# First feed forward, its weight loads and the second attention's query preparation put in another order

## What was changed

Loads: WuqT and WukT count on a semaphore of their own, so do WuvT and Wo2, and these two are issued behind the first two expert chunks; the other nine stay on `attn2_loaded`. TensorE waits for WuqT and WukT alone before the query products, computes 12 of 16 heads ahead of the turn of the first hidden tile (8 before), has the kv latent rows before the second turn, and has idle products in three places (5, 3 and 3) in place of one (10). ScalarE casts two chunks (three before) ahead of the hidden moves and moves both halves of `Aq` before the second hidden tile. GpSimd takes the inverse root of the first attention ahead of all low parts, and then five chunks (three and three before) ahead of the next root. VectorE makes `Aqr` and the rope rows of `Aq` ahead of the feed forward's residual. In the second attention only the first four pairs have a rope fill; for pairs 4 to 7 VectorE multiplies swapped 32-row pieces of the own fill by the sine, two more operations on 32 x 512 a pair, which read PSUM at other rows than they write. The reads of fills 4 and 5 lie in rounds 0 and 1. ScalarE loads the table of Exp first and casts pairs 2 and 3 before the exponentials of the first quad.

```diff
...
 START = {"moe1": 4, "moe2": 5, "moe3": AHEAD}
-EARLY_SPLIT = 3
+EARLY_SPLIT = 2
 SPLIT_AHEAD = 5
...
 IDLE = {"ffn0": (5, 22), "moe1": (1, 6), "attn2": (3, 13), "moe2": (3, 13), "moe3": (3, 13), "attn3": (3, 18),
-        "moe4": (3, 10), "hidden rows": (5, 10), "first scores": (0, 11), "routing": (6, 10)}
+        "moe4": (3, 10), "hidden gates": (5, 5), "hidden rows": (5, 3), "hidden turned": (5, 3), "first scores": (0, 11), "routing": (6, 10)}
 ROUTED = {n: i for i, n in enumerate(("moe1", "moe2", "moe4"))}
...
-FILLS = {0: (("own", 4, 4), ("own", 5, 5)), 1: (("rope", 2, 7),), 2: (("own", 6, 7),), 3: (("own", 7, 7),), 4: (("rope", 3, 7),)}
+FILLS = {0: (("own", 4, 4), ("own", 5, 5)), 2: (("own", 6, 7),), 3: (("own", 7, 7),)}
+FILL_READS = {0: (("own", 4, 4),), 1: (("own", 5, 5),), 2: (("own", 6, 7),), 3: (("own", 7, 7),)}
+TURNED_ROPE = 4
 FIRST_FILLS = (("own", 0, 4), ("rope", 0, 7), ("own", 1, 5), ("own", 2, 2), ("own", 3, 3), ("rope", 1, 6))
...
         Wkvc, Wdq, Wkr = sb("Wkvc", [P, KD, KVC]), sb("Wdq", [P, KD, QC]), sb("Wkr", [KVC, R2])
-        absorbed = arena("absorbed", 12 * 1024)
-        Aq, Aqr = absorbed([QC, H2, P]), absorbed([QC, H2, R2])
+        absorbed = arena("absorbed", 10 * 1024)
+        Aq, Aqr = absorbed([QC, H2, P]), absorbed([QC, 2 * TURNED_ROPE, R2])
         owners2 = absorbed([P, 32, MOES["moe2"]["F"]], BF16, at=0)
...
             load(seg[:, :], "seg", "tokens_loaded")
-            for dst, n in ((WuqT, "WuqT"), (WukT, "WukT"), (WuvT, "WuvT"), (Wqr, "Wqr"), (Wkvc[:, :, :], "Wkvc"),
-                           (Wdq[:, :, :], "Wdq"), (Wkr[:, :], "Wkr"), (qcos[:, :], "qcos"), (qsin[:, :], "qsin"),
-                           (kcos, "kcos"), (ksin, "ksin"), (kidx[:, :], "kidx"), (Wo2, "Wo2")):
+            for dst, n in ((WuqT, "WuqT"), (WukT, "WukT")):
+                load(dst, n, "query_weights_loaded")
+            for dst, n in ((Wqr, "Wqr"), (Wkvc[:, :, :], "Wkvc"), (Wdq[:, :, :], "Wdq"), (Wkr[:, :], "Wkr"),
+                           (qcos[:, :], "qcos"), (qsin[:, :], "qsin"), (kcos, "kcos"), (ksin, "ksin"),
+                           (kidx[:, :], "kidx")):
                 load(dst, n, "attn2_loaded")
...
-            for n in range(RAW + SPLIT):
+            for n in range(EARLY_SPLIT):
+                load_chunk(n)
+            for dst, n in ((WuvT, "WuvT"), (Wo2, "Wo2")):
+                load(dst, n, "output_weights_loaded")
+            for n in range(EARLY_SPLIT, RAW + SPLIT):
                 load_chunk(n)
...
             inverse_root("ffn0")
-            pool.wait_ge(sem("Ak_ready"), 1)
-            low_parts(range(EARLY_SPLIT))
             inverse_root("attn1")
-            low_parts(range(EARLY_SPLIT, SPLIT))
+            low_parts(range(SPLIT - 1))
             inverse_root("moe1")
-            low_parts(range(SPLIT, MOES["moe2"]["first"]))
+            low_parts(range(SPLIT - 1, MOES["moe2"]["first"]))
...
             for g in range(1, PAIRS // 2):
-                pool.wait_ge(sem("q_fill_read"), ALL_FILLS.index(next(f for f in ALL_FILLS if f[:2] == ("rope", g))) + 1)
                 for hp in (2 * g, 2 * g + 1):
+                    needed = ("rope", g) if hp < TURNED_ROPE else ("own", hp)
+                    pool.wait_ge(sem("q_fill_read"), ALL_FILLS.index(next(f for f in ALL_FILLS if f[:2] == needed)) + 1)
                     q1, q2 = (q[KVC:P, :, :] for q in qs[hp % 4])
...
-            for t in range(NT):
+            def move_hqT(t):
                 act.wait_ge(sem("hq_turned"), t + 1)
                 A.copy(hqT[t].rearrange("p c t -> p (c t)"), bank16(4 * (1 - t))[0:FC0, :]).then_inc(sem("hqT_ready"), 1)
-                act.wait_ge(sem("Aq_ready"), t + 1)
-                some = slice(t * H2 // 2, (t + 1) * H2 // 2)
-                A.copy(Aq[:, some, 0:KVC], ps[0:QC, 6 + t, :].rearrange("p (h c) -> p h c", c=KVC)).then_inc(sem("Aq_moved"), 1)
...
+            def move_Aq(j):
+                act.wait_ge(sem("Aq_ready"), j + 1)
+                some = slice(j * H2 // 2, (j + 1) * H2 // 2)
+                A.copy(Aq[:, some, 0:KVC], ps[0:QC, 6 + j, :].rearrange("p (h c) -> p h c", c=KVC)).then_inc(sem("Aq_moved"), 1)
...
+            move_hqT(0)
+            move_Aq(0)
+            move_Aq(1)
+            move_hqT(1)
             turn_back_cw("moe3")
...
+            act.wait_ge(sem("ones_ready"), 4)
+            A.activation(es3[:, 0:1], ones[:, 0:1], ACT.Exp)
             query_hi(0)
+            query_hi(1)
             def move_spread2(p):
...
                     move_turned2(i - 2)
-                if i in (0, 2, 4):
+                if i in (2, 4):
                     query_hi(i // 2 + 1)
...
-            pe.wait_ge(sem("attn2_loaded"), 16 * 13)
...
+            def latent_rows():
...
+                pe.wait_ge(sem("attn2_loaded"), 16 * 9)
+                pe.wait_ge(sem("Aq_moved"), 2)
+                for k in range(KD):
+                    ins = pe.matmul(ps[0:KVC, 7, 0:S], Wkvc[:, k, :], ctxT[:, k, :], start=(k == 0), stop=(k == KD - 1))
+                ins.then_inc(sem("kvT_ready"), 1)
...
+            pe.wait_ge(sem("query_weights_loaded"), 32)
+            pe.wait_ge(sem("sg0_ready"), 1)
+            idle_products("hidden gates")
             pe.wait_ge(sem("h0_ready"), 1)
-            query_products(range(8))
+            query_products(range(12))
             idle_products("hidden rows")
             turn_hq(0)
-            query_products(range(8, 12))
+            query_products(range(12, H2))
             pe.wait_ge(sem("w2q_ready"), 1)
             ffn0_out(0)
+            latent_rows()
             turn_hq(1)
-            query_products(range(12, H2))
+            idle_products("hidden turned")
             ffn0_out(1)
...
+            pe.wait_ge(sem("output_weights_loaded"), 32)
             out_products(0)
...
-            pe.wait_ge(sem("Aq_moved"), 2)
-            for k in range(KD):
-                ins = pe.matmul(ps[0:KVC, 7, 0:S], Wkvc[:, k, :], ctxT[:, k, :], start=(k == 0), stop=(k == KD - 1))
-            ins.then_inc(sem("kvT_ready"), 1)
...
             half = R2 // 2
-            dve.wait_ge(sem("attn2_loaded"), 16 * 13)
+            dve.wait_ge(sem("attn2_loaded"), 16 * 9)
             ch.do(V.tensor_copy(segf[:, :], seg[:, :]))
...
+            some = slice(0, 2 * TURNED_ROPE)
+            ch.do(V.tensor_scalar(Aqr[:, :, 0:half], Wqr[:, some, half:R2], -1.0, None, ALU.mult))
+            ch.do(V.tensor_copy(Aqr[:, :, half:R2], Wqr[:, some, 0:half]))
+            ch.sync()
+            V.tensor_copy(Aq[:, :, KVC:P], Wqr[:, :, :]).then_inc(sem("Aqr_ready"), 1)
             for t in range(NT):
...
-            ch.do(V.tensor_scalar(Aqr[:, :, 0:half], Wqr[:, :, half:R2], -1.0, None, ALU.mult))
-            ch.do(V.tensor_copy(Aqr[:, :, half:R2], Wqr[:, :, 0:half]))
-            ch.sync()
-            V.tensor_copy(Aq[:, :, KVC:P], Wqr[:, :, :]).then_inc(sem("Aqr_ready"), 1)
             for t in range(NT):
...
                                           qcos[:, :].unsqueeze(1).to_broadcast([P, 2, S]), ALU.mult)
+                    if j >= TURNED_ROPE:
+                        ch.do(ins)
+                        quarter = R2 // 2
+                        for rows, at, sign in ((slice(P - quarter, P), slice(KVC, KVC + quarter), -1.0),
+                                               (slice(KVC, KVC + quarter), slice(P - quarter, P), 1.0)):
+                            ins = V.scalar_tensor_tensor(qs[j % 4][1][at, :, :],
+                                                         ps[rows, bank, :].rearrange("p (h s) -> p h s", s=S), sign,
+                                                         qsin[rows, :].unsqueeze(1).to_broadcast([quarter, 2, S]),
+                                                         ALU.mult, ALU.mult)
+                            if rows.stop == P:
+                                ch.do(ins)
+                        ch.sync()
                 else:
-                    if j >= 2:
-                        dve.wait_ge(sem("q2_ready"), 2 * j - 2)
                     some = slice(2 * j % 4, 2 * j % 4 + 2)
...
                                     ).then_inc(sem("attn_max_ready"), 1)
-                for f in FILLS.get(i, ()):
+                for f in FILL_READS.get(i, ()):
                     read_fill2(f)
```

## The program it belongs to

```python
x = x + quantised_matmul(layernorm(x), ctx_2048)
x = x + L0_ffn(layernorm(x))          # int8 activations, ternary weights:
    # h = silu(bitlinear(x, w1)) * bitlinear(x, w3);  y = bitlinear(h, w2)
    # bitlinear(x, w) = act_quant(x) @ weight_quant(w).T, row maxima of x and of h
x = x + L1_xattn(layernorm(x))        # softmax(x ctx^T / 16) ctx, one head
x = x + L1_ffn(layernorm(x))          # 8 experts, top 2
# L2_xattn: H = 16 heads, KVC = 64, QC = 96, R = 64
kv_c = kv @ W_kvc;  q_c = q @ W_dq
q_nope, q_rope = q_c @ W_uq, rope(q_c @ W_qr)
k_nope, v, k_rope = kv_c @ W_uk, kv_c @ W_uv, rope(kv_c @ W_kr)
scores = (q_nope . k_nope + q_rope . k_rope) * scale, masked by segment
out = softmax(scores) @ v @ W_o       # x += out
x = x + L2_ffn(layernorm(x))          # 32 experts, threshold routing
x = x + L3_xattn(...)                 # 4 token-owned experts
x = x + L3_ffn(...)                   # attention, then 8 experts, top 2
```

## Baseline

| | before |
|---|---|
| median of 3 runs | 340.21 us (338.03 to 364.93) |
| the profiled execution's own time | 337.15 us |
| its span, slowest core (5) | 335.3 us (cores 330.4 to 335.3) |
| PE busy | 284.4 us, 85% |
| DVE busy | 204.4 us, 61% |
| ACT busy | 160.4 us, 48% |
| POOL busy | 137.0 us, 41% |
| chain that ended last | PE 57%, DVE 15%, issue 3%, ACT 3%, POOL 2% |
| DMA | 39.38 MB, mean 117 GB/s |

### Profiler output for the unedited kernel

The page is one execution under the profiler, slowest core; times in us unless marked ns, Lnnn a source line. Parts: engine busy times, 40 slices in busy tenths (PEclk is TensorE's granted clock), DMA queues, the critical chain, the costliest instruction groups (busy, mean ns, idle before and its releaser), DMA issues.

```text
span 335.3 us, 5331 instructions; the slowest of 8 cores (330.4 to 335.3 us)
## 1 busy us (share of the span) xinstructions
PE 284.4 (85%) x1896; PEld 223.7 (67%) x1896; DVE 204.4 (61%) x543; ACT 160.4 (48%) x334; POOL 137.0 (41%) x96
## 2 busy tenths in 40 slices
PE   1074778889989799999997999999888996899996
PEld 0032555579947686686585999996775864478885
DVE  5979636859757725233477877776786775452211
ACT  0577176345223555735752555543413754276651
POOL 2010165008310631500354987876307500069970
PEclk9999699999999979999999999999999998999999
DMA  6999964663300000000153565438074000479500
GB/s 176 237 263 330 309 200 142 186 67 111 126 0 2 0 2 0 2 1 1 49 142 80 164 189 166 127 108 271 1 199 179 0 2 0 132 256 280 179 3 16
DMA packets 13566, 39.38 MB, mean 117 GB/s; under 512 B 2603, under 2 KB 4139, under 8 KB 13323
## 3 DMA queue, kind: packets, MB, share of 16 engines
q1 hardware_dynamic: 13539, 39.04, 39.1%
HBM read 38.90 MB, written 0.13 MB: 116 GB/s over the span
## 4 chain that ended last, share of the span: by engine, by line
PE 57%; DVE 15%; issue 3%; ACT 3%; POOL 2%; DVEq 0%; POOLq 0%
PE ps L978 13%; PE ps L990 7%; PE ps L1250 7%; PE ps L1266 4%; PE ps L1090 3%; PE ps L1133 2%; PE ps L1123 2%; PE ps L1109 2%; DVE h_hi L1681 2%; PE ps L1047 2%; DVE ps L1677 2%; PE ps L1172 2%; DVE small L1675 2%; PE ps L1067 1%; PE ps L1092 1%
## 5 line engine op out<-in xcount | busy, mean ns | idle before, releaser
L425 POOL TENSOR_TENSOR rounded<-raw,rounded 128x768 fp32r<-128x768 f32 (+1 forms) x43 | 74.0, 1733 | 77.9 <-ACT rounded L502 71.3
L978 PE MATMUL ps<-x_hi,rounded 128*128 128x256 f32 x312 | 51.7, 288 | 1.3 <-POOL rounded L425 0.7
L502 ACT CAST rounded<-raw 128x768 fp32r<-128x768 f32 (+1 forms) x43 | 33.6, 794 | 23.0 <-PE ps L990 16.0
L978 PEld LDWEIGHTS ps<-x_hi,rounded 128*128 128x128 f32 x312 | 42.7, 191 | 2.1 <-POOL rounded L425 1.0
L418 POOL TENSOR_TENSOR rstd<-rtmp,neghalf 128x2 f32<-128x2 f32 (+1 forms) x10 | 7.5, 747 | 69.0 <-DVE rtmp L1306 44.0
L990 PE MATMUL ps<-rounded,h_hi 128*128 128x256 f32 x172 | 29.0, 291 | 5.4 <-DVE h_hi L1681 5.4
L618 ACT ACTIVATE small<-ps 128x256 f32<-128x256 f32 x43 | 16.5, 385 | 33.9 <-PE ps L978 33.8
L978 PE MATMUL ps<-x_lo,rounded 128*128 128x256 f32 x156 | 31.5, 283 | 0.0
L796 PE MATMUL ps<-zero,ident 128*128 128x512 bf16 x126 | 31.1, 401 | 0.0
L990 PEld LDWEIGHTS ps<-rounded,h_hi 128*128 128x128 f32 x172 | 23.5, 191 | 7.9 <-DVE h_hi L1681 6.2
L1675 DVE TENSOR_TENSOR small<-ps,small 128x256 f32<-128x256 f32 x43 | 18.1, 420 | 15.9 <-ACT small L618 9.7
(11 more groups left out here) (306 smaller groups left out, 599.0 us busy)
## 6 DMA issues: line engine op xcount, KB each, us to landing
raw<-in_moe_w SPq DMA_DIRECT2D x35, 384.0 KB, 3.8
big<-in_moe_w SPq DMA_DIRECT2D x10, 768.0 KB, 7.4
raw<-in_moe_w SPq DMA_DIRECT2D x6, 768.0 KB, 8.2
big<-in_Wo SPq DMA_DIRECT2D x1, 2048.0 KB, 16.6
raw<-in_moe_w SPq DMA_DIRECT2D x8, 256.0 KB, 2.7
big<-in_WuqT SPq DMA_DIRECT2D x1, 768.0 KB, 12.0
big<-in_w1T SPq DMA_DIRECT2D x1, 704.0 KB, 7.2
big<-in_w3T SPq DMA_DIRECT2D x1, 704.0 KB, 10.0
```

The source lines that it names most:

```text
L425: G.tensor_tensor(w_lo[n % SPLIT][:, 0:width], raw[:, n % RAW, 0:width], w_hi[n % SPLIT][:, 0:width].bitcast(F32), ALU.subtract).then_inc( ...
L502: A.copy(w_hi[n % SPLIT][:, 0:width], raw[:, n % RAW, 0:width]).then_inc(sem("w_hi_made"), 1)
L978: ins = pe.matmul(ps[:, c % GU, j * T:(j + 1) * T], w[j][:, k, :], v[:, k, :], start=(i == 0), stop=(i == len(passes) - 1))
```

## On the chip

Faster: a run takes 1.0% less time than it did.

The changed kernel takes 334.66 us (median of 4 runs, 333.76 to 336.2) beside 339.12 us for the kernel before: ratio 0.9898, 95% interval 0.9863 to 0.9933. The medians are 4.5 us apart, but one of the four runs before took 364.93 us, far above the others, and without it the median before is 338.03 us and the change is worth 3.4 us, which is the 1% of the ratio. On a second chip the ratio came out as 0.9899 (0.9848 to 0.995).

The account below looks back on a forecast made before the run. The prediction took one semaphore to bound the kernel where the change acts first: query products wait for all thirteen loads. Gains of 4.1 and 2.1 us made 6.2 off 340.21, nearly 334; it predicted 334.0 us, range 330.0 to 338.5.

Parts of the forecast that it names:

- The loads and the second output product: First feed forward: query products no longer wait for Wo, so the second output product ends near 42.5, about 4.9 us earlier.
- The scores of the first attention: First attention: scores, at 52.20 us before, come some 3.5 us earlier, as not all of the 4.9 us arrives.
- ScalarE's late casts of the expert weights: Ahead of the first attention: four casts of 0.8 to 0.9 us each precede saving x, the last ending near 47.
- The expert layer passes this on: 4.1 us: First expert layer: bound by TensorE, it passes on the earlier scores and the freed VectorE time, 4.1 us.
- VectorE's rope copies: First attention, between scores and residual: VectorE is freed of these copies, worth about 0.6 us more.
- The second attention: Second attention: earlier low parts and a rope read off the chain, less added small VectorE operations, net 2.1 us.
- casting pairs 2 and 3 ahead of the exponentials: Second attention: first exponentials slip about 1.7 us, but the low parts that third scores await end some 1.6 earlier.
- the longer own read: Second attention: every later own read carries two small operations more, of which 0.9 us was counted as cost.
- the rope read gone: Second attention: the rope read at 132.85 us leaves the chain, two operations of 0.7 us.
- The slower way that the forecast feared: Attention rounds lengthen 0.7 us each through exponentials awaiting GpSimd's rotations and added VectorE reads; with first gain lost, near 342 us.

## Review

### Why the prediction was right in the second attention and missed where the first lead went

It forecast 334.0 us, 6.2 us less than the 340.21 us of the kernel before; measured were 334.66 us and a ratio of 0.990 (0.986 to 0.993), which is 3.4 us less than 338.03 us, the median before without its run of 364.93 us. That the total came so close is luck in part: the gain was put 2.8 us too high and the starting time 2.2 us too high. One step of the sum was wrong, and one was right for another reason than its own.

- **The loads and the second output product: right in kind, a little large.** Forecast was that the query products, freed of the wait for the weight Wo, let the second output product of the feed forward end 4.9 us earlier. As a mean of the eight cores it ended at 42.80 us in place of 46.45, 3.7 us earlier. It followed the quantised second hidden tile by 3.2 us (6.9 before), near the 3.4 of the forecast; the 4.9 was read on core 5, where this way was the longest of all before (8.4), and there the gain was 4.1.
- **The scores of the first attention: right in size, not in cause.** Forecast was a lead of 3.5 us, because ScalarE's late casts of the expert weights would hold the rest back; measured were 3.4 (47.86 for 51.28). The last cast ended near the forecast 47 us (46.3 as a mean, 46.8 on core 5), but held nearly nothing: on the three cores whose clock was still full, the scores started 4.8 us behind the output product, as on seven of the eight cores before. On the other five it was 5.2, because the turn of the rows already ran at half clock (1.1 us for 0.66). The lead at the output product was 1.2 us smaller than forecast and the loss behind it 1.2 us smaller, and the two cancel.
- **"The expert layer passes this on: 4.1 us": wrong, and this is the main miss.** The step took it that the work between the scores and the expert layer would last as long as before, less 0.6 for VectorE's rope copies. It lasted 16.4 us in place of 14.2, and only 1.2 of the 3.4 us reached the expert layer. The rope copies were no part of the miss: from the attention products to the expert layer five cores need 6.3 us for 7.0. The expert layer itself then passed on all that reached it (42.5 us to the second attention's scores in both kernels).
- **Main cause of the loss: TensorE's half clock in the first attention.** From the first score to the last attention product the cores need 9.8 us for 7.2 as a mean, and 6.8 at full clock. The granted clock was below 1.00 between 48 and 54 us on all eight cores, 0.50 on several; on the slowest core four score products took 2.08 us for 1.13, eight attention products 3.78 for 1.99. In the kernel before it was below 1.00 there on four cores, but only two of them (1 and 3) had lost it in this stage, and they needed 15.4 us to the expert layer where the others needed 13.8. The change had made the hole ahead of this stage larger: the kv rows had gone from it to the gap before the second turn, and TensorE stood idle 2.53 us in place of 1.67 before the attention's rows were turned. With nine idle products in the hole (0.48 us idle) the clock stayed 1.00 on all cores up to 60 us and the attention products ended 3.2 us earlier. With the kv rows put back (1.68 us) four cores of eight lost the clock. It was not the added load: with the hole filled TensorE had no less work between 20 and 42 us (busy 19.2 us; 18.9 in the changed kernel, 16.5 before) and kept its clock, and eight idle products fewer earlier on (17.7), with the hole left at 2.53 us, did not help: all eight cores lost the clock. In the Trainium skill, "TensorE: Matmul & The Clock Gate", section "What's actually happening", the default state is throttled and activity releases the throttle; these runs agree, as activity put into the hole kept the clock at 1.00.
- **A second price lay below it.** The change also makes five GpSimd low parts in one row (8.9 us) where there were three (5.3), and the earlier stage brings VectorE's segment masks under them. A mask operation of 0.35 us then takes up to 2.0, and one of 0.48 up to 1.9. In the kernel before, all four ran behind the low parts at 0.34 and 0.48 on every core. While the clock was low this cost nothing on five cores, because the attention products came later still, and 0.8 us on the other three. With the hole filled it took the place of the clock: 8.45 us from the end of the attention products to the expert layer for 6.6, then a new hole of 1.65 us with half clock behind it on five cores, time 335.0, no gain that can be told. With the hole filled and the masks moved to a wait in the expert layer the kernel took 328.98 us (ratio 0.976, 0.968 to 0.983), and the way from the scores to the expert layer was 13.08 us on every core. Here the whole lead arrives: the expert layer starts at 60.60, 4.9 us before that of the kernel before. The Trainium skill, "SBUF — State Buffer", section "Who interferes with whom", says that a VectorE instruction with two SBUF inputs, or in a mode that uses both ports, and a GpSimd instruction that reads SBUF exclude each other for the whole instruction. The trace agrees: with the hole filled, the mask operations of 1.70 and 1.91 us on core 4 end at 51.83 and 53.77, just behind the ends of two low parts (51.67 and 53.49), and one low part takes 1.8 us. The share of the masks alone, without the filled hole, was not run.
- **The second attention: right.** Forecast 2.1 us; measured 2.1 as a mean of the cores (58.25 for 60.38 from its first score to the next expert layer), 1.75 on cores at full clock in both. The other 0.4 is luck: two cores of the kernel before were at half clock for a while in this stage, which the forecast did not count. Its terms as well, on the two slowest cores: casting pairs 2 and 3 ahead of the exponentials brought the third scores 1.5 us nearer to the first (forecast 1.6); the longer own read cost 0.7 in the next round (0.9); the rope read gone gave 1.0 one round on (1.4). The slower way that the forecast feared, 0.7 us more in every round, came true in that one round alone. Put on the kernel before by itself, this part gave 336.1 us, ratio 0.990 (0.988 to 0.993), the same ratio as the whole change.
- **Not foreseen: 0.4 us lost behind it.** From the second expert layer to the end the cores need 164.8 us for 164.4; four cores of eight had a granted clock of 0.91 between 165 and 185 us, none before. With the second attention's part alone it is the same (165.0 us, three cores), so it does not need the new order of the first feed forward. No run was made on its cause.

In short: most of the 1% comes from the second attention (2.1 of the 2.9 us by which the cores' mean span fell). The first feed forward brought the scores 3.4 us nearer, and the first attention gave back 2.2 us of that, by TensorE's half clock behind a hole that the change itself had made larger.

### What to carry to other kernels

Work that is taken out of a wait of TensorE makes the hole larger; look at the granted clock of the stage behind the hole on all cores, not only at what moved, and keep something in the hole. When a stage comes earlier, ask what now runs beside it: here, VectorE operations of 0.35 and 0.48 us on SBUF operands took up to 2.0 beside long GpSimd operations, and moving them to a wait of VectorE cost under 0.1 us. And when a fix moves one stage and not the total, read the next stage before the fix is given up.

### What the runs showed of the hardware that was not expected

- The same hole does not always cost the clock. Counted are cores below 1.00 between 48 and 54 us. Idle 1.67 or 1.68 us ahead of the first attention: 2 of 6 in the kernel before (its two other cores were at half clock ahead of the stage and had no hole), 2 of 8 with the second attention's part alone, 4 of 8 with the kv rows back. Idle 2.53 us: 23 of 24 core executions in three profiles (the changed kernel twice, fewer idle products once). Idle 0.48 us: none of 16. A hole of 1.58 to 1.65 us ahead of the expert layer went with a fall on 10 of 11 core executions in three profiles.
- VectorE's mask operations with all operands in SBUF took 0.9 to 2.0 us beside GpSimd's low parts in place of 0.35 and 0.48, and on some cores two of them did so one after the other. Operations on one element a partition (0.15 us, the negated row maximum at 49.94 us with the hole filled) ran at 0.15 us beside the same low parts as well.
- Half clock in one short stage on two cores is seen in the time of the whole kernel, as the slowest core is what counts: with the second attention's part alone the two cores that lost the clock in the first attention had spans of 333.7 and 334.1 us, the others 329.7 to 331.1. With the clock held and the masks moved the spans lie within 325.0 to 327.2 us, where the changed kernel had 327.8 to 332.0; with the clock held in the first attention alone they lie within 327.6 to 333.2.
